# Additive attention masks made during the first graph stage, kept in DRAM and loaded as bf16

## The edit

In stage A each adjacency tile is now read twice by ScalarE: once for the f16 mask (`mask`), once for the bf16 additive mask (`keep_mask`), written to `neg`, which lies in the space of the second expert stage's weights. ScalarE then issues a DMA that stores it (0.5 MB per graph) to the DRAM tensor `masks`. Both come at the end of `body_a`, after the second f16 mask, for both graphs of the next pair; for the first pair they come in the prologue. The next load into `adjI` waits for `keep_mask` instead of `mask`. In stage C ScalarE makes no masks; SyncE loads the bf16 masks straight into `adjF` (0.5 MB per graph), each as soon as `c_sums` is done with the buffer. The order on SyncE differs: the masks of the pair before are loaded ahead of a pair's `ys` rows, where the adjacency of the same pair was loaded behind them. The weights of the second expert stage wait for the last stores.

```diff
@@ -80,6 +80,7 @@
 
 
         slots = [nc.dram_tensor(f"slots{l}", [E * CAP + G, ROW // 2], U32).ap() for l in range(2)]
+        masks = nc.dram_tensor("masks", [NB * P, T * N], BF16).ap()
         ys = [nc.dram_tensor(f"ys{l}", [K * TOK, D], F32).ap() for l in range(2)]
 
 
...
@@ -119,6 +120,7 @@
 
         adjI = [sb(f"adjI{j}", [P, T * N], I32) for j in range(2)]
         adjF = [sb(f"adjF{j}", [P, T * N], F16) for j in range(2)]
+        neg = [wx[1][:, j * T * N:(j + 1) * T * N].bitcast(BF16) for j in range(2)]
         xn = [sb(f"xn{j}", [P, T * D]) for j in range(2)]
         xT = [sb(f"xT{j}", [P, N]) for j in range(2)]
         hh = [sb(f"hh{j}", [P, T * (D + 1)], F16) for j in range(2)]
...
@@ -196,8 +198,8 @@
         s_always = sem("s_always")
         s_out = sem("s_out")
         s_cb = sem("s_cb")
-        A = sems("A", "adj0 adj1 conv nm xn tr xt proj hh hl upd agg read fin")
-        C = sems("C", "adj0 adj1 y0 y1 conv comb u r nm xn tr xt proj wh sum bias e p ptr pt av fin mn ex")
+        A = sems("A", "adj0 adj1 st0 st1 neg conv nm xn tr xt proj hh hl upd agg read fin")
+        C = sems("C", "adj0 adj1 y0 y1 comb u r nm xn tr xt proj wh sum bias e p ptr pt av fin mn ex")
         R = [sems(f"R{l}", "u r xr hi rows t x lg mk d th pf pos sc0 sc1 cnt tab pad") for l in range(2)]
         M = [sems(f"M{l}", "ld0 ld1 ld2 ld3 mt0 mt1 mt2 mt3 up bc gelu lo y yt ytt yr sc0 sc1 sc2 sc3") for l in range(2)]
         Z = sems("Z", "y0 y1 y2 y3 add")
...
@@ -348,26 +350,30 @@
                              x[q * NB // 4:(q + 1) * NB // 4].rearrange("b (t p) d -> p (b t) d", p=P)).then_inc(s_x[q], 16)
 
             load_x(0)
-            def load_adj(S, i):
+            def load_adj(i):
                 for j in range(2):
-                    wait(sp, S["conv"], 2 * i + j - 1)
+                    wait(sp, A["neg"], 2 * i + j - 1)
                     sp.dma_start(adjI[j][:, :].rearrange("p (t n) -> p t n", n=N),
                                  adj[bass.ds(2 * i + j, 1)].rearrange("o (t p) n -> p (o t) n", p=P)
-                                 ).then_inc(S[f"adj{j}"], 16)
+                                 ).then_inc(A[f"adj{j}"], 16)
+
+            def load_mask(b, j):
+                wait(sp, C["sum"], b - 1)
+                sp.dma_start(adjF[j][:, :].bitcast(BF16), masks[bass.ds(b * P, P), :]).then_inc(C[f"adj{j}"], 16)
 
             sp.dma_start(cw[:, :], pack).then_inc(s_c, 16)
-            load_adj(A, 0)
+            load_adj(0)
             sp.dma_start(ioq[:, :], iotaq).then_inc(s_i, 16)
             for q in range(1, 4):
                 load_x(q)
-            load_adj(A, 1)
+            load_adj(1)
             for h in range(2):
                 sp.dma_start(stage[:, 2048 * h:2048 * (h + 1)].rearrange("p (e h) -> p e h", h=HID[0]),
                              W1a[4 * h:4 * h + 4].rearrange("e d h -> d e h")).then_inc(s_w[0], 16)
                 sp.dma_start(stage[:, 4096 + 2048 * h:4096 + 2048 * (h + 1)].rearrange("p (e c d) -> p e c d", c=4, d=D),
                              W2a[4 * h:4 * h + 4].rearrange("e (c p) d -> p e c d", p=P)).then_inc(s_w[0], 16)
             with sp.Fori(2, NP) as i:
-                load_adj(A, i)
+                load_adj(i)
 
             def pads(l):
 
...
@@ -436,7 +442,8 @@
             sp.dma_start(stage[:, 4096:6144].rearrange("p (e c d) -> p e c d", c=2, d=D),
                          W2b.rearrange("e (c p) d -> p e c d", p=P)).then_inc(s_w[1], 16)
             fetch_others(0)
-            sp.wait_ge(A["conv"], NB)
+            for j in range(2):
+                sp.wait_ge(A[f"st{j}"], 16 * NB // 2)
             scattered(0)
 
             def graph1(i):
...
@@ -444,12 +451,15 @@
                     load_y(0, C, 2 * i + j, j, yb[j], 2)
 
             graph1(0)
-            load_adj(C, 0)
-            load_adj(C, 1)
+            for j in range(2):
+                load_mask(j, j)
             graph1(1)
             with sp.Fori(2, NP) as i:
+                load_mask(2 * i - 2, 0)
+                load_mask(2 * i - 1, 1)
                 graph1(i)
-                load_adj(C, i)
+            load_mask(NB - 2, 0)
+            load_mask(NB - 1, 1)
             pads(1)
             fetch_first(1)
             fetch_others(1)
...
@@ -528,6 +538,8 @@
             def weights_hi(l, e):
                 if l == 1:
                     act.wait_ge(s_w[1], 16 * 2)
+                    for j in range(2):
+                        act.wait_ge(A[f"st{j}"], 16 * NB // 2)
                 for src, factor, (hi, lo) in weight_parts(l, e):
                     last = nc.scalar.activation(hi, src, ACT.Copy, scale=factor)
                 last.then_inc(W_[l]["hi"], 1)
...
@@ -556,17 +568,21 @@
                     act.wait_ge(S["tr"], b + 1)
                     nc.scalar.activation(xT[j][:, :], graph_bank(S, j), ACT.Copy).then_inc(S["xt"], 1)
 
-            def mask(S, b, j, n):
-
-                if S is A:
-                    wait(act, A["agg"], b - 1)
-                    act.wait_ge(A[f"adj{j}"], 16 * n + 16)
-                    nc.scalar.activation(adjF[j][:, :], adjI[j][:, :], ACT.Copy).then_inc(A["conv"], 1)
-                else:
-                    wait(act, C["sum"], b - 1)
-                    act.wait_ge(C[f"adj{j}"], 16 * n + 16)
-                    nc.scalar.activation(adjF[j][:, :].bitcast(BF16), adjI[j][:, :], ACT.Identity,
-                                         bias=off[:, 0:1], scale=-NEG).then_inc(C["conv"], 1)
+            def mask(b, j, n):
+
+                wait(act, A["agg"], b - 1)
+                act.wait_ge(A[f"adj{j}"], 16 * n + 16)
+                nc.scalar.activation(adjF[j][:, :], adjI[j][:, :], ACT.Copy).then_inc(A["conv"], 1)
+
+            def keep_mask(b, j, n):
+
+                wait(act, A[f"st{j}"], 16 * n)
+                nc.scalar.activation(neg[j], adjI[j][:, :], ACT.Identity, bias=off[:, 0:1], scale=-NEG).then_inc(A["neg"], 1)
+
+            def store_mask(b, j):
+
+                act.wait_ge(A["neg"], b + 1)
+                act.dma_start(masks[bass.ds(b * P, P), :], neg[j]).then_inc(A[f"st{j}"], 16)
 
             def route_hi(l, p, w=0):
 
...
@@ -609,17 +625,26 @@
                     route_x(0, p, 0, 1)
                     route_hi(0, p, w)
                 if more(i):
-                    mask(A, 2 * i + 2, 0, i + 1)
+                    mask(2 * i + 2, 0, i + 1)
                 if p is not None:
                     route_tanh(p)
                 if more(i):
                     graph_x(A, i + 1, 0, 1)
-                    mask(A, 2 * i + 3, 1, i + 1)
+                    mask(2 * i + 3, 1, i + 1)
+                    keep_mask(2 * i + 2, 0, i + 1)
+                    keep_mask(2 * i + 3, 1, i + 1)
+                    store_mask(2 * i + 2, 0)
+                    store_mask(2 * i + 3, 1)
 
             norm(A, 0, 0, 1)
             graph_x(A, 0, 0, 1)
+            act.wait_ge(s_m, 2)
             for j in range(2):
-                mask(A, j, j, 0)
+                mask(j, j, 0)
+            for j in range(2):
+                keep_mask(j, j, 0)
+            for j in range(2):
+                store_mask(j, j)
             pairs_by_two(act, body_a)
 
             def experts(l):
...
@@ -694,8 +719,6 @@
                         copy_pt(2 * p + 1, T - 1)
                     if q > 0 and has(i):
                         copy_pt(2 * i + (q - 1) // T, (q - 1) % T)
-                    if q == 0 and has(i + 1):
-                        mask(C, 2 * i + 2, 0, i + 1)
                     if q == 1 and has(i):
                         wh_part(2 * i + 1, 1)
                     if q == 2 and has(p):
...
@@ -707,7 +730,6 @@
                         graph_x(C, i + 1, 0)
                     if q == 4 and has(i + 1):
                         graph_x(C, i + 1, 1)
-                        mask(C, 2 * i + 3, 1, i + 1)
                     if q == 5 and has(i + 1):
                         wh_part(2 * i + 2, 0)
                     if q == 5 and has(p):
...
@@ -718,8 +740,6 @@
                     if q == 6 and has(i):
                         elu_exp(2 * i, 0)
 
-            for j in range(2):
-                mask(C, j, j, 0)
             norm(C, 0, 0, 1)
             graph_x(C, 0, 0, 1)
             wh_part(0, 0)
...
@@ -1286,10 +1306,10 @@
                 wait_alone(dve, (C["comb"], K * (2 * i + 2)))
                 graph_statistics(i)
 
-            def c_sums(b, j, t):
+            def c_sums(b, j, t, n):
 
                 if t == 0:
-                    wait_alone(dve, (C["proj"], b + 1), (C["conv"], b + 1))
+                    wait_alone(dve, (C["proj"], b + 1), (C[f"adj{j}"], 16 * n + 16))
                 last = nc.vector.tensor_tensor_reduce(
                     out=tt(j, t), in0=bank(7), in1=adjF[j][:, t * N:(t + 1) * N].bitcast(BF16), scale=1.0,
                     scalar=-3.0e38, op0=ALU.add, op1=ALU.max, accum_out=rowb[j][:, 2 * T + t:2 * T + t + 1])
...
```

(18 more changed lines are left out.)

## The program it belongs to

```python
# x: (16, 512, 128) f32, adj: (16, 512, 512) int32
def L0_gnn(x):                       # first graph stage
    a = adj.astype(f32); h = x @ W_msg
    msg = einsum('bij,biu->bju', a, h) / maximum(sum(a, axis=1), 1)[..., None]   # 0 where degree is 0
    return relu(x @ W_upd + msg + bias)
def L1_gnn(h):                       # attention stage
    Wh = h @ W.T; s1 = Wh @ a1; s2 = Wh @ a2
    e = leaky_relu(s1[:, :, None] + s2[:, None, :], 0.2)
    e = where(adj == 0, -9e15, e)
    return elu(softmax(e, axis=-1) @ Wh)
x = x + L0_gnn(layernorm(x))
x = x + L0_ffn(layernorm(x))         # 8 experts, 2 chosen per token, weighted
x = x + L1_gnn(layernorm(x))
x = x + L1_ffn(layernorm(x))         # 8 experts, 2 chosen per token
```

## Baseline

| | before |
|---|---|
| median of 3 runs | 1184.78 us |
| profiled execution: own time | 1188.59 us |
| profiled execution: span | 1186.8 us |
| VectorE busy | 825.4 us (70%) |
| TensorE matmul busy | 742.4 us (63%) |
| GpSimd busy | 610.6 us (51%) |
| ScalarE busy | 561.5 us (47%) |
| chain that ended last | PE 36%, DVE 23%, issue 13%, DMA 11%, ACT 7%, POOL 7% |
| adjacency loads | 32 of 1024 KB, 5.6 us to landing |
| HBM read, written | 61.75 MB, 48.82 MB |

### Profiler output for the unedited kernel

How to read it: one execution, slowest core, us unless ns; L and a number is a source line. 1 busy time by engine, 2 the same in 40 slices (tenths; PEclk the granted TensorE clock), 3 DMA queues, 4 the chain that set the end, 5 groups by cost and what they waited for, 6 DMA issues and landing times.

```text
span 1186.8 us, 19915 instructions
## 1 busy us (share of the span) xinstructions
PE 742.4 (63%) x4011; PEld 506.4 (43%) x4012; DVE 825.4 (70%) x2889; ACT 561.5 (47%) x947; POOL 610.6 (51%) x590
## 2 busy tenths in 40 slices
PE   3276776466999999805575646557532576767700
PEld 2265665362554454403465546546531233333300
DVE  4888788844999999815877867886654365555516
ACT  3255454103666666526766656575420344444300
POOL 0016666772777777720115525534545277777750
PEclk9777677657999999958978787896755699888855
DMA  9623432136444443252333133110103444444329
GB/s 301 216 84 119 134 143 79 53 116 155 96 90 85 99 91 83 48 186 98 107 108 111 64 120 111 60 58 33 38 28 109 105 97 94 94 100 103 78 64 361
DMA packets 184878, 128.10 MB, mean 108 GB/s; under 512 B 135766, under 2 KB 144987, under 8 KB 184818
## 3 DMA queue, kind: packets, MB, share of 16 engines
q1 hardware_dynamic: 158194, 87.53, 27.3%
q0 software_dynamic: 18176, 35.72, 9.1%
q10 hardware_dynamic: 8448, 4.20, 1.2%
HBM read 61.75 MB, written 48.82 MB: 93 GB/s over the span
## 4 chain that ended last, share of the span: by engine, by line
PE 36%; DVE 23%; issue 13%; DMA 11%; ACT 7%; POOL 7%; SPq 2%; DVEq 1%; POOLq 0%; ACTq 0%
POOL slots L484 4%; PE ps L863 4%; PE ps L780 3%; PE ps L936 3%; PE ps L865 3%; PE ps L864 3%; PE ps L874 3%; PE ps L875 3%; PE ps L876 3%; DMA rows<-slots 3%; POOL ys L507 2%; DVE st L988 2%; PE ps L925 2%; DVE stage L1317 2%; DMA stage<-ys 2%
## 5 line engine op out<-in xcount | busy, mean ns | idle before, releaser
L638 ACT ACTIVATE eb<-ps,bcur 128x512 f32<-128x512 f32 x234 | 159.7, 687 | 157.7 <-PE ps L865 145.1
L507 POOL DMA_INDIRECT ys<-eb,idg x160 | 163.0, 1019 | 96.0 <-issue 53.5
L484 POOL DMA_INDIRECT slots<-rows,posi x128 | 132.3, 1033 | 141.8 <-DVE posi L1122 105.1
L1244 DVE CAST adjI<-eb 128x512 f16<-128x512 f32 x234 | 104.2, 445 | 111.2 <-ACT eb L638 111.0
L507 POOL DMA_INDIRECT ys<-upd,idg x152 | 156.8, 1031 | 47.1 <-issue 45.3
L1245 DVE TENSOR_TENSOR adjF<-eb,adjI 128x512 f16<-128x512 f32 x234 | 164.5, 703 | 8.1
L863 PE MATMUL ps<-rows,wx 128*128 128x512 f16 x234 | 94.3, 403 | 93.4 <-DMA rows<-slots 92.7
L925 PE MATMUL ps<-cw,stage 128*128 128x128 f32 x256 | 54.7, 350 | 124.9 <-DVE stage L1317 124.7
L925 PEld LDWEIGHTS ps<-cw,stage 128*128 128x128 f32 x256 | 36.5, 177 | 147.0 <-DVE stage L1317 113.9
L865 PE MATMUL ps<-rows,wx 128*128 128x512 f16 x234 | 94.5, 404 | 0.0
L864 PE MATMUL ps<-rows,wx 128*128 128x512 f16 x234 | 94.4, 403 | 0.0
(11 more groups left out here) (188 smaller groups left out, 1735.8 us busy)
## 6 DMA issues: line engine op xcount, KB each, us to landing
adjI<-in_adj_dram SPq DMA_DIRECT2D x32, 1024.0 KB, 5.6
eb<-ys SPq DMA_DIRECT2D x32, 256.0 KB, 4.9
stage<-ys SPq DMA_DIRECT2D x32, 256.0 KB, 5.0
slots<-padr SPq DMA_DIRECT2D x18, 288.0 KB, 2.3
out_dram<-xs ACTq DMA_DIRECT2D x16, 256.0 KB, 7.6
stage<-in_L_ffn_W_dram SPq DMA_DIRECT2D x3, 1024.0 KB, 10.4
ys<-eb,idg POOLq DMA_INDIRECT x160, 2.4
ys<-upd,idg POOLq DMA_INDIRECT x152
```

The costliest lines, as they stand in the source:

```text
L484: nc.gpsimd.indirect_dma_start(slots[l], bass.IndirectOffsetOnAxis(ap=posi[w][:, c:c + 1], axis=0), held(l, w)[:, c * ROW:(c + 1) * ROW].b ...
L507: nc.gpsimd.indirect_dma_start(ys[l], bass.IndirectOffsetOnAxis(ap=idg[k][:, 2 * h:2 * h + 1], axis=0), yrow[k][:, h * D:(h + 1) * D], Non ...
L638: nc.scalar.activation(hbuf(q), bank(q), ACT.Gelu, bias=bcur[k4][:, c:c + 1], scale=1.0 / WS).then_inc(S["gelu"], 1)
```

## Expected

Not bandwidth but an in-order loop of VectorE, TensorE and ScalarE was taken as the bound. Plus 23, minus 17, plus 2 gave +8 us at most; with delays partly absorbed, likeliest 1190 us, range 1176 to 1206.

## On the chip

The edit cost 0.56% of the run time.

The median of 20 runs is 1189.99 us (1185.48 to 1194.77) against 1184.33 us (1177.11 to 1191.47) for 20 runs of the kernel before: a ratio of 1.0056, 95% interval 1.0038 to 1.0074. The change makes the kernel slower by about half a per cent. The near standstill is the difference of two much larger moves, one in each graph stage. The runs of the same kernel scatter by some 10 us, more than the two medians differ; the interval comes from all 40 runs.

The account below looks back on a forecast made before the run.

Parts of the forecast that it names:

- waits elsewhere: Delays in stage A may partly be taken up by other waits, so the likeliest time is 1190 us; no separate size given.
- Stage A, at each boundary between pairs: Ahead of ScalarE's `upd` and `hh` copies: 4.6 us added, 1.65 us slack, about 3.0 us lost per pair, 18 us for six.
- The first boundary: First of seven bodies in stage A: its added delay is hidden by VectorE's remaining statistics of the input, so it costs nothing.
- Stage A, the prologue: Before stage A's loop the first pair's two masks are on the chain, so the added work costs 4.6 us more.
- The stores: Two DMA issues by ScalarE ahead of its stage A copies, estimated at 0.4 us each from SyncE's issue.
- Stage C, the steady loop: Odd graph's mask is on the chain, 1.99 us in each of seven pairs: 14 us gained; even graph's mask gives nothing.
- Stage C, the start: Adjacency loads stand ahead of the second pair's `ys`; with the change this stretch gets about 3 us shorter.
- The rows requested later: In stage C, `ys` rows requested after the odd graph's sums come just in time or slightly late: 2 us lost.
- The way to a faster kernel: Stage A slack leaves 11 us lost, stage C's even mask gains 7 us: 1172 us; chance of over 1% faster 0.13.

## Review

### Why the prediction was right

The forecast was 1190 us; 1189.99 us was measured, against 1184.33 before (ratio 1.0056, interval 1.0038 to 1.0074). Its sum was 23 us lost in stage A, 17 us won in stage C and 2 us lost to loads requested later, 8 us in all, which gives 1193 us. The last 3 us to 1190 were taken off for waits elsewhere that might take up part of the delay, without a row. So the two large terms are right in mechanism and near in size, and that the time fits to the microsecond is luck. The main cause: sixteen ScalarE passes of 2.0 us were moved from stage C, where those of the odd graphs delayed the round and those of the even graphs did not, to a place in stage A, ahead of ScalarE's copies of `upd` and `hh`, where they made VectorE wait in the prologue and at six of the seven boundaries between pairs. With stage A's half of the change alone the kernel took 1207.2 us (ratio 1.0224), with stage C's half alone 1162.89 us (0.9859).

**Stage A, at each boundary between pairs: right in mechanism, near in size, with some luck.** The forecast was 4.6 us of new work ahead of ScalarE's copies of `upd` and `hh`, 1.65 us of it taken up by slack (VectorE was late by that much when it came to use `hh`), so 3.0 us a boundary and 18 us for the six that carry it. In the profiles before and after, VectorE's first `hl` of a pair starts 5.58 us later at pair 1 (61.85 against 56.27) and 23.35 us later at pair 7 (228.13 against 204.78): 17.8 us over six boundaries, 2.96 on average, 2.35 to 3.79 at one. The new work measures 4.66 us on average. But the slack was read at one boundary, and in the same profile it is 0.63, 1.22, 1.65, 0.77, 1.33 and 1.02 us at the six: 1.65 is the largest, the mean is 1.10. With the mean, the same sum gives 3.6 us a boundary; what took up the other 0.6 us is not shown. Nor is the measured 2.96 firm: the same six rounds took 148.5 us in the profile before and 141.6 us in that of the kernel with only stage C changed, and 163.9 to 166.3 us in four kernels with the changed stage A, which leaves 2.6 to 4.1 us a boundary. The first boundary was to be hidden behind VectorE's statistics of the input. VectorE doesn't wait for `hh` there, but the delay grows from 4.3 to 5.6 us, so 1.2 us of it is not hidden.

**Stage A, the prologue: right.** 4.6 us were forecast, since the two masks of the first pair are on the chain there; the first `hl` starts at 28.80 us instead of 24.46, 4.3 us later. With the prologue's passes moved behind the copies it starts at 23.94 us.

**That position and not amount decides: shown.** With the passes and stores kept but the even graph's pass placed between ScalarE's copies for the two graphs, and the odd graph's ahead of the tanh, where ScalarE waits anyway, the kernel took 1170.22 us (ratio 0.9909), and stage A ended at 227.4 us instead of 246.9 (223.9 before the change). ScalarE was as busy (129.64 and 129.83 us), so neither its load nor the added DMA traffic explains the bulk of the loss. What is left, 3.5 us by these profiles and 7.3 us against the 1162.89 us of stage C's half alone, has a visible reason: the adjacency buffers come free later, and the f16 mask waits 0.61 to 5.08 us for its load at each of the seven boundaries. The Trainium skill, in "Perfetto Trace Analysis", section "Identifying the Most-Contended Engine", advises to take the engine of the highest occupancy first. Here that is VectorE, at 163.2 of 204 us in stage A. In this trace its busy time did not change (163.17 and 163.21 us) while the stage grew by 23 us: what grew is its wait for ScalarE, which was busy for only 99 of 204 us before and got its new work in the wrong place.

**The stores: near in size, by another way.** The forecast put two issues of 0.4 us, 0.8 us a pair, ahead of ScalarE's copies. An issue takes 0.34 to 0.43 us, but the first runs beside the second pass, so only one stands ahead of the copies; with the time around it the gap is 0.70 us at the boundary timed from 109.68 us, and 0.49 to 1.19 us in all. Without the stores, and with adjacency bits loaded in place of the masks, the kernel took 1185.12 us (ratio 1.0033), the gap was gone, and stage A ended at 242.6 us, 4.3 us earlier. Seven gaps of 0.7 us would be 4.9 us; the intervals of the two ratios overlap, so the size stays uncertain. The Trainium skill says in "DMA: Bandwidth & Descriptors", section "Rules for kernel authors", that spreading DMAs over several engines gains no bandwidth and saves only issue time on the sequencers. The trace agrees that an issue takes time on the queue that makes it: 0.34 to 0.43 us on ScalarE's, here ahead of a copy that others wait for. No run here shows what spreading does to the bandwidth.

**Stage C, the steady loop: right.** 14 us were forecast for the odd graph's mask and nothing for the even graph's. A pass of the same size put back into the changed kernel in the odd place lengthened stage C from 374.9 to 388.0 us (13.1 us; the kernel took 1199.49 us), and put back in the even place it left it at 374.8 us (the kernel took 1190.18 us). By the medians the odd pass costs 9.3 us, so 14 is at the upper end. The chain that ended last holds the odd pass in all seven rounds, 13.2 us in sum. Against the kernel with the even pass the rounds grow unevenly, by 0.2 to 2.9 us from one pair's first row sums to the next's, and TensorE, at a granted clock of 0.75 of full speed against 0.79, is busy for 218.2 us instead of 204.6; how much of the growth is the pass and how much the slower clock that came with it was not separated. In the odd place ScalarE has just copied `xT`, after waiting 5.77 us for TensorE at the round shown of the change, and the exponentials that VectorE needs next come right behind:

```profile
741.40 0.60 ACT L569 ACTIVATE xT<-ps 128x512 f32<-128x512 f32 x1 [5.77 <-PE ps L777]
741.89 0.71 ACT L709 ACTIVATE stage<-stage,rowb 128x512 f32<-128x512 f32 x1
```

**Stage C, the start: right in size.** About 3 us were forecast. From the first combination to the first row sums it took 20.9 us before (517.6 to 538.5) and 17.4 us after (539.7 to 557.1), 3.5 us less. Before, this stretch held two adjacency loads and two masks ahead of the normalization.

**The rows requested later: a small miss, by a term that is near zero.** The forecast saw that a pair's expert rows are now requested only after the sums of the odd graph, and put 2 us on it. In the profile after, VectorE waits for these rows only once past the start of stage C, for 1.22 us at the third pair's combination (579.37 us). The loads land 4.3 us after issue (median) and are in time in every later pair:

```profile
579.37 1.49 DVE L1302 TENSOR_TENSOR xs<-xs,eb 128x512 f32<-128x512 f32 x2 [1.22 <-DMA eb<-ys]
```

Without this term the sum is 6 us, 1191 us, near the measured time without any discount.

**The way to a faster kernel.** The strongest case against the forecast had 11 us instead of 23 lost in stage A and 7 us won by the even graph's mask, 1172 us in all. Neither came: stage A ended 23.0 us later, and the even graph's pass put back costs nothing that shows.

**What stays open.** The halves alone multiply to 1.0080, 9.5 us of 1184, where the whole change costs 6.6 us by its ratio. The intervals of the halves, 0.6% each way, cover this difference; nothing here says that they interact. The loss of a boundary in stage A (2.6 to 4.1 us) and the price of the odd pass in stage C (1.3 to 1.9 us) are known no better than that.

### What to carry to other kernels

Work moved to an engine with a low busy share is not free: find the instruction behind which it will stand, who waits for that instruction, and how long the waiter was already late. Read the slack in every round and not in one: here it was 0.63 to 1.65 us against 4.6 us of work, and the loss was 2.4 to 3.8 us a round between the two profiles. The same passes are nearly free a few instructions away, where the engine waits for another one, as long as the buffer that they read is not needed sooner; two places in one loop were worth 1.3 to 1.9 us and nothing that shows for the same pass.

### What was not expected of the hardware

Stage A of the same code, but for one wait in the prologue, ended at 223.9 us in one profile and at 216.3 us in another (the kernel before, and the kernel with only stage C changed); TensorE's granted clock in the stretch was 0.73 and 0.76 of full speed, VectorE's busy time 163.2 and 162.6 us, TensorE's 132.7 and 126.4 us. So the end of stage A in a single profile is good to some 8 us, and differences of that size are to be read from timed runs. The steps between pairs are no surer: they carry 6.9 of the 7.6 us. Stage C scattered less: 374.9, 375.1 and 373.0 us in three kernels that have the changed stage C, 374.8 us in one that has the even pass besides, and 372.0 us in the one with stage A as before.

The adjacency loads of 1 MB took a median of 7.1 us to land in the change, against 5.6 us before. Nothing waited for them there; with the passes moved into the gaps, the later requests showed as waits of 0.61 to 5.08 us ahead of the f16 mask.
